# Packed values in both layers of a two-layer attention kernel, with new queue orders

## The chip, the cores and the metric

The kernel runs on one core of a Trainium2 chip. The metric is the device time of one execution in microseconds (us), lower is better. TensorE is called PE below, VectorE DVE, ScalarE ACT, GpSimd POOL; SyncE (SP) issues the DMAs.

## The reference

Input x is 8 x 1024 tokens of width 512, the context 8 x 64 rows of width 512. Layer 0 is a Perceiver layer, layer 1 a causal cross attention; both have 16 heads of 32:

```python
q, k, v = heads(x @ Wq + bq), heads(ctx @ Wk + bk), heads(ctx @ Wv + bv)
x = x + (softmax(q @ k.T / sqrt(32)) @ v) @ Wo + bo
x = x + gelu(x @ W1 + b1) @ W2 + b2                      # width 2048
Q, K, V = relu(x @ Wq1.T + bq), relu(ctx @ Wk1.T + bk), relu(ctx @ Wv1.T + bv)
s = where(key_mask == 0 or key > query, NEG, Q @ K.T / sqrt(32))
out = (softmax(s) * query_mask) @ V + x
out = gamma * (out - mean) / (std + 1e-8) + beta
```

With 64 context rows the causal mask cuts only the first 64 queries of each batch.

## The kernel before

**Numbers in two parts.** The matmuls read fp32r, and each operand is split into a rounded high part and a low rest (`_hi`, `_lo`). A product is hi x hi + hi x lo + lo x hi, three matmuls. ACT makes the high parts, DVE or POOL the low ones.

**Tiles and phases.** The 8192 tokens are 16 tiles of 512. Phase one (`second` is false) runs the first layer's attention (tile `a`) and the first half of the MLP (tile `m`), phase two the second half of the MLP and the second layer's attention. In each period of the main loop (`over_periods`, line 49) one attention tile and one MLP tile are interleaved; in phase two `m` is one ahead of `a`. Half of the tiles, those with `a.u == 0`, start a batch and take the causal mask in phase two. There is an opening (context keys and values, tile 0), a passage between the phases (no attention) and a closing (attention of tile 31).

**Order.** All order is written by hand: each engine has its own `body` and works strictly in that order, with semaphores between them. PE's `body` is at line 1442: `first(j)` makes one group of 128 hidden rows (12 matmuls), `then(g)` one output group of the MLP (12), `queries(c)` a chunk of 4 heads' queries (12), `score(c)` its scores (12 of 256 columns), `turn(c)` the 8 transposes of the probabilities, `values(c)` probabilities times values, `turn_out(b)` 4 transposes of the result for the layer norm.

**The attention chain of a chunk.** ACT presets the scores bank with the key mask (phase two, `preset`, line 627); PE adds the scores; DVE's `shift` (multiply and add of the causal mask where `a.u == 0`, row maximum, subtract) frees the one scores buffer; ACT's `exps` takes the exponential; DVE's `invert` sums and inverts; POOL's `normalise` (434) multiplies; PE turns; ACT's `high_probs` and DVE's `low_probs` split. Each chunk uses slot `c % 2` of its buffers.

**Values.** In phase one they are packed: `v_cols` holds, per group e of two heads, 64 columns of high and 64 of low parts, high ones first for e = 0 and last for e = 1, in one stationary matrix. So two matmuls (pT_hi, pT_lo) per e give both in bank `acc[:, e]`, on the two halves of the partitions, and 4 matmuls serve a chunk. ACT's `low_parts` (line 652) copies the other half across to `o_part`, DVE adds. Both banks are taken by each chunk. In phase two `v_hl` keeps the parts apart: 6 matmuls per chunk into one bank, `acc[:, c % 2]`, and one DVE add onto `x_res`.

**MLP banks.** `mlp` has two banks used in turn: `first(6)` waits until gelu(4) has read its bank, `first(5)` until `add_mlp(3)` has. Exp and gelu are in different function tables of ACT, and each change is a table load; the compiler puts it in. Per period there are two.

**Opening.** PE alternates the context's projections (`kv_group(g)`) with tile 0's attention. ACT's `rectify(g)` and `high_kv(g)`, POOL's `low_kv(g)` and SP's `store_kv(g)` carry each projection to DRAM through two slots, `g % 2`; `high_kv(g)` waits until the store of group g - 2 has landed.

## Time and profile before

| | us |
|---|---|
| three runs | 2552.41, 2558.79, 2559.28 (median 2558.79) |
| profiled execution | 2556.97, its span 2555.2 |
| PE busy | 2485.1 (97%), 12232 matmuls |
| DVE, ACT, POOL busy | 1401.1 (55%), 1213.1 (47%), 952.5 (37%) |
| mean clock of PE | 0.994 of 2.4 GHz |

The profile is one execution. A timeline row gives the start of an instruction, its length, the engine, the line, what it writes and reads, and in brackets the idle time of the engine before it with what ended it. A matmul overlaps its neighbours, so PE's pace is the distance of starts, not the length shown.

### The profile page before, as it was taken

How to read it: one execution, taken by the hardware profiler on the slowest of the kernel's cores; microseconds unless marked ns; L12 is line 12 of the kernel's file. 1: busy time of each engine (PE TensorE's matmuls, PEld its weight loads, DVE VectorE, ACT ScalarE, POOL GpSimd, SP SyncE). 2: the span in 40 equal slices, each digit the busy share in tenths (PEclk: the TensorE clock that was granted, in tenths of full speed). 3: DMA queues.
4: the chain of work that ended last, by engine and by line, in shares of the span. 5: the costliest groups of instructions: out<-in, count | busy, mean ns of one | idle time of the engine just before them, and what ended most of it. 6: DMA issues, size and time to landing. Idle time of an engine off the chain costs nothing.

```text
span 2555.2 us, 34124 instructions
## 1 busy us (share of the span) xinstructions
PE 2485.1 (97%) x12232; PEld 2076.9 (81%) x12232; DVE 1401.1 (55%) x2000; ACT 1213.1 (47%) x1766; POOL 952.5 (37%) x670
## 2 busy tenths in 40 slices
PE   8899999999999999999999999999999999999996
PEld 7688888888888888888878888888888888888885
DVE  6556554565545655456532656555565655556556
ACT  5544444444344443444433455445545554554554
POOL 5532222322323223232222244544444454444445
PEclk9899999999999999999999999999999999999998
DMA  6612222112221122210252111121211111121200
GB/s 228 214 29 72 87 87 82 29 61 86 86 82 40 50 86 86 82 56 34 71 167 93 50 57 35 57 68 66 74 66 59 37 63 55 66 74 66 75 17 34
DMA packets 150894, 187.12 MB, mean 73 GB/s; under 512 B 58032, under 2 KB 66480, under 8 KB 150832
## 3 DMA queue, kind: packets, MB, share of 16 engines
q1 hardware_dynamic: 150832, 186.30, 22.1%
q8 instruction: 38, 0.62, 0.1%
q14 instruction: 24, 0.20, 0.0%
HBM read 110.25 MB, written 75.76 MB: 73 GB/s over the span
## 4 chain that ended last, share of the span: by engine, by line
PE 85%; DVE 7%; ACT 3%; issue 2%; POOL 1%; DMA 1%; SPq 0%; DVEq 0%; ACTq 0%
PE mlp L1283 26%; PE mlp L1305 23%; PE acc L1332 12%; PE acc L1426 7%; PE turned L1382 4%; PE acc L1400 3%; DVE row_max L957 2%; PE scores L1364 2%; DVE probs L959 2%; PE scores L1368 2%; PE scores L1366 2%; PE acc L1408 1%; PE acc L1409 1%; PE acc L1439 1%; ACT g_full L686 1%
## 5 line engine op out<-in xcount | busy, mean ns | idle before, releaser
L434 POOL TENSOR_TENSOR probs<-probs,row_inv 128x1024 f32<-128x1024 f32 x126 | 240.1, 1905 | 747.5 <-DVE row_inv L980 531.7
L920 DVE TENSOR_TENSOR g_lo<-g_full,g_hi 128x512 fp32r<-128x512 f32 x256 | 212.3, 830 | 473.5 <-ACT g_hi L692 473.5
L686 ACT ACTIVATE g_full<-mlp,bias 128x512 f32<-128x512 f32 x256 | 176.1, 688 | 311.5 <-PE mlp L1283 311.3
L625 ACT ACTIVATE probs<-probs 128x1024 f32<-128x1024 f32 x126 | 133.5, 1060 | 355.5 <-DVE probs L959 355.5
L934 DVE TENSOR_TENSOR x_res<-mlp,x_res 128x512 f32<-128x512 f32 x192 | 132.2, 689 | 214.9 <-PE mlp L1305 214.5
L451 POOL TENSOR_TENSOR xo_lo<-x_res,xo_hi 128x512 fp32r<-128x512 f32 x64 | 82.7, 1293 | 347.7 <-ACT xo_hi L700 347.7
L1283 PE MATMUL mlp<-h_hi,w1b_hi 128*128 128x512 f32 x512 | 205.1, 401 | 5.6 <-DVE x_res L934 5.6
L1332 PE MATMUL acc<-xo_hi,wq_hi 128*128 128x512 f32 x512 | 201.3, 393 | 4.0 <-DVE k_lo L1129 2.8
L1305 PE MATMUL mlp<-g_hi,w2b_hi 128*128 128x512 f32 x512 | 203.9, 398 | 0.3
L1283 PE MATMUL mlp<-h_hi,w1a_hi 128*128 128x512 f32 x512 | 201.1, 393 | 2.7 <-ACT g_full L686 2.7
L1283 PE MATMUL mlp<-h_hi,w1a_lo 128*128 128x512 f32 x512 | 200.3, 391 | 0.0
L1305 PE MATMUL mlp<-g_hi,w2a_hi 128*128 128x512 f32 x512 | 199.8, 390 | 0.3
L1305 PE MATMUL mlp<-g_lo,w2b_hi 128*128 128x512 f32 x512 | 200.0, 391 | 0.0
L1305 PE MATMUL mlp<-g_hi,w2b_lo 128*128 128x512 f32 x512 | 200.0, 391 | 0.0
L1283 PE MATMUL mlp<-h_lo,w1a_hi 128*128 128x512 f32 x512 | 200.0, 391 | 0.0
L1283 PE MATMUL mlp<-h_hi,w1b_lo 128*128 128x512 f32 x512 | 199.9, 390 | 0.0
L1283 PE MATMUL mlp<-h_lo,w1b_hi 128*128 128x512 f32 x512 | 199.8, 390 | 0.0
L1332 PE MATMUL acc<-xo_lo,wq_hi 128*128 128x512 f32 x512 | 199.7, 390 | 0.0
L1305 PE MATMUL mlp<-g_lo,w2a_hi 128*128 128x512 f32 x512 | 199.6, 390 | 0.0
L1305 PE MATMUL mlp<-g_hi,w2a_lo 128*128 128x512 f32 x512 | 199.5, 390 | 0.0
L1332 PE MATMUL acc<-xo_hi,wq_lo 128*128 128x512 f32 x512 | 199.2, 389 | 0.0
L968 DVE TENSOR_REDUCE row_sum<-probs 128x16 f32<-128x1024 f32 x126 | 153.5, 1218 | 66.5 <-ACT probs L625 66.5
(183 smaller groups left out, 5974.9 us busy)
## 6 DMA issues: line engine op xcount, KB each, us to landing
x_in<-in_xT SPq DMA_DIRECT2D x16, 1024.0 KB, 7.1
x_res<-in_xT SPq DMA_DIRECT2D x16, 1024.0 KB, 12.4
x_hi_scratch<-h_hi SPq DMA_DIRECT2D x16, 1024.0 KB, 9.1
x_lo_scratch<-h_lo SPq DMA_DIRECT2D x16, 1024.0 KB, 11.1
y_scratch<-x_res SPq DMA_DIRECT2D x16, 1024.0 KB, 4.6
h_hi<-x_hi_scratch SPq DMA_DIRECT2D x16, 1024.0 KB, 5.2
h_lo<-x_lo_scratch SPq DMA_DIRECT2D x16, 1024.0 KB, 7.6
x_res<-y_scratch SPq DMA_DIRECT2D x16, 1024.0 KB, 5.2
```

What stands on the lines that cost most here:

```text
L434: pool.tensor_tensor(p3, p3, row_inv[:, c % 2].unsqueeze(2).to_broadcast([P, HEADS, S]), ALU.mult).then_inc(probs_ready, 1)
L451: pool.tensor_tensor(xo_lo[:, c], x_res[:, m.u, c], xo_hi[:, c], ALU.subtract).then_inc(x2_lo_made, 1)
L625: act.activation(probs_of(a, c), probs_of(a, c), ACT.Exp, scale=SCALE).then_inc(exp_made, 1)
L686: act.activation(g_full[:, j % 2], mlp[:, j % 2], ACT.Gelu_apprx_tanh, bias=b1[:, JH * second + j:JH * second + j + 1]).then_inc(gelu_made, 1)
L920: dve.tensor_tensor(g_lo[:, j % 4], g_full[:, j % 2], g_hi[:, j % 4], ALU.subtract).then_inc(g_lo_made, 1)
L934: dve.tensor_tensor(x, mlp[:, g % 2], x, ALU.add).then_inc(y_made, 1)
L968: dve.tensor_reduce(row_sum[:, c % 2], p3, AX_X, ALU.add).then_inc(sum_made, 1)
L1283: mm = pe.matmul(mlp[:, j % 2], w[:, j, c], x[:, c], start=(i == 0), stop=(i == 11))
L1305: mm = pe.matmul(mlp[:, g % 2], w[:, j, c * P:(c + 1) * P], x[:, jj], start=(i == 0), stop=(i == 11))
L1332: mm = pe.matmul(acc[:, c % 2], w[:, k, c * P:(c + 1) * P], x[:, k], start=(i == 0), stop=(i == 11))
L1382: mm = pe.transpose(turned[:, e, b * P:(b + 1) * P], probs_of(a, c)[:, at_col:at_col + P], ident[:])
L1426: mm = pe.matmul(acc[:, c % 2], w[:, k, c * P:(c + 1) * P], x[:, k], start=(i == 0), stop=(i == 11))
```

## The change

The second phase uses `v_cols` and the packed product too: 4 matmuls per chunk into both banks, then two half-height adds onto `x_res` (`add_banks`), ACT's `low_parts` and one full add (`add_parts`). `v_hl`, its clearing on POOL (`v_rezeroed`) and its late load are gone; the first values of layer 1 are loaded as soon as `v_cols` is free. In the last tile (`closes`) odd chunks use the banks of `mlp`. The orders on all engines are new in several places: `preset` of chunk 1 ahead of `exps(0)`, `high_probs(0)` ahead of `queries(3)` in phase two, `add_mlp(3)` ahead of `shift(3)`, `values(1)` behind `first(6)`, the transposes of the result behind `then(6)` and `then(7)` in place of `then(5)` and `then(6)`; in phase one `queries(2)` ahead of `score(1)` and `low_queries(2)` ahead of `shift(1)`; in the opening `low_parts` and `high_probs` ahead of `rectify` and `high_kv`, and stores 10 and 11 ahead of two loads. The diff, cut (declarations, POOL's order in the opening and its clearing left out; indentation halved; a hunk is headed by its line in the kernel before):

```diff
@@ -222 @@
+def value_bank(a, e, c):
+  return mlp[:, e] if closes(a) and c % 2 else acc[:, e]
@@ -252 @@
 for part in range(2):
-  if layer:
-    col = (2 * e + g) * HD
-    dst = v_hl[g * S:(g + 1) * S, part, :, e, col:col + HD]
-  else:
-    col = (2 * (part ^ e) + g) * HD
-    dst = v_cols[g * S:(g + 1) * S, :, e, col:col + HD]
-  sp.dma_start(dst.bitcast(F32), src[e, g][:, part]).then_inc(v_loaded, 16)
+  col = (2 * (part ^ e) + g) * HD
+  sp.dma_start(v_cols[g * S:(g + 1) * S, :, e, col:col + HD].bitcast(F32),
+        src[e, g][:, part]).then_inc(v_loaded, 16)
@@ -317 @@
 sp.dma_start(x_res[:, 0], x0_dram[:, :, columns(0)]).then_inc(res_loaded[0], 16)
+for g in range(10, 12):
+  store_kv(g)
 sp.dma_start(x_in[:], x0_dram[:, :, columns(1)]).then_inc(x_loaded, 16)
...
 sp.dma_start(w2a_raw[0][:], w2v[:, 0:4]).then_inc(w2a_loaded[0], 16)
-for g in range(10, 13):
-  store_kv(g)
+store_kv(12)
 sp.wait_ge(t_ready, 8)
@@ -361 @@
 following = next_keys(second, a)
-if following is not None and not (a.fixed and a.n == NT - 1):
+if following is not None:
   sp.wait_ge(v_ready, 4 * a.n + 4)
@@ -370 @@
     sp.dma_start(wq1_raw[:], io["wq1"].rearrange("(c p) n -> p c n", p=P)).then_inc(late_loaded, 16)
-    sp.wait_ge(v_rezeroed, 1)
-    load_v(*following)
 if a is None:
@@ -657 @@
 rows, other = halves(e)
-act.activation(o_part[rows, c % 2], acc[other, e], ACT.Copy).then_inc(o_part_made, 1)
+act.activation(o_part[rows, c % 2], value_bank(a, e, c)[other], ACT.Copy).then_inc(o_part_made, 1)
@@ -731 @@
   split_high(w1[1][0], w1_raw[1], 2, w1_hi_made)
+preset_next(second, a, 0)
 exps(a, 0)
-preset_next(second, a, 0)
 queries(second, a, 2)
...
 preset_next(second, a, 1)
+high_probs(a, 0)
 if second:
   queries(second, a, 3)
-high_probs(a, 0)
 exps(a, 2)
@@ -746 @@
 gelu(second, m, 4)
-if not second:
-  low_parts(a, 0)
+low_parts(a, 0)
 gelu(second, m, 5)
...
 gelu(second, m, 6)
-if not second:
-  low_parts(a, 1)
+low_parts(a, 1)
 high_probs(a, 3)
 gelu(second, m, 7)
+low_parts(a, 2)
 if not second:
-  low_parts(a, 2)
   if a is None:
@@ -775 @@
   return
+low_parts(a, 3)
 x2_high(m, 0)
 x2_high(m, 1)
+x2_high(m, 2)
 outputs(a, 0)
 outputs(a, 1)
-x2_high(m, 2)
+x2_high(m, 3)
+preset_next(second, a, 3)
 outputs(a, 2)
 outputs(a, 3)
-x2_high(m, 3)
-preset_next(second, a, 3)
@@ -845 @@
 exps(a, 3)
+low_parts(a, 0)
 rectify(10)
-low_parts(a, 0)
+high_probs(a, 2)
 values(a, 0)
 rectify(11)
-high_probs(a, 2)
 high_kv(10, kv_masked, 3)
 low_parts(a, 1)
+high_probs(a, 3)
+values(a, 1)
 high_kv(11, kv_masked, 4)
-values(a, 1)
-high_kv(12, kv_masked, 5)
-high_probs(a, 3)
 low_parts(a, 2)
...
 values(a, 2)
-high_kv(13, kv_masked, 6)
 low_parts(a, 3)
+high_kv(12, kv_masked, 5)
 values(a, 3)
 high_w1(1)
+high_kv(13, kv_masked, 6)
 high_kv(14, kv_masked, 7)
@@ -893 @@
 high_probs(a, 1)
+low_parts(a, 0)
 for b in range(QB):
...
 high_probs(a, 2)
+low_parts(a, 1)
 high_probs(a, 3)
+low_parts(a, 2)
+low_parts(a, 3)
 for b in range(QB):
@@ -987 @@
-def values(second, a, c):
+def values(a, c):
+  if a is None:
+    return
+  n = 4 * a.n + c
+  wait(dve, o_lo_made, n - 1)
+  for e in range(2):
+    rows, other = halves(e)
+    dve.wait_ge(o_part_made, 2 * n + e + 1)
+    dve.tensor_tensor(o_full[rows, c % 2], acc[rows, e], o_part[rows, c % 2], ALU.add).then_inc(v_added, 1)
+def add_banks(a, c):
   if a is None:
...
   x = x_res[:, a.u, c]
-  if second:
-    if c == 0:
-      dve.wait_ge(sum_step, 3 * (a.n - NT) + 3)
-    dve.wait_ge(v_ready, n + 1)
-    dve.tensor_tensor(x, acc[:, c % 2], x, ALU.add).then_inc(v_done, 1)
-  else:
-    wait(dve, o_lo_made, n - 1)
-    for e in range(2):
-      rows, other = halves(e)
-      dve.wait_ge(o_part_made, 2 * n + e + 1)
-      dve.tensor_tensor(o_full[rows, c % 2], acc[rows, e], o_part[rows, c % 2], ALU.add).then_inc(v_added, 1)
+  if c == 0:
+    dve.wait_ge(sum_step, 3 * (a.n - NT) + 3)
+  dve.wait_ge(v_ready, n + 1)
+  for e in range(2):
+    rows, other = halves(e)
+    dve.tensor_tensor(x[rows], value_bank(a, e, c)[rows], x[rows], ALU.add).then_inc(v_added, 1)
+def add_parts(a, c):
+  if a is None:
+    return
+  n = 4 * a.n + c
+  x = x_res[:, a.u, c]
+  dve.wait_ge(v_added, 2 * n + 2)
+  dve.wait_ge(o_part_made, 2 * n + 2)
+  dve.tensor_tensor(x, x, o_part[:, c % 2], ALU.add).then_inc(v_done, 1)
@@ -1073 @@
 invert(second, a, 0)
-shift(second, a, 1)
 if not second:
   low_queries(a, 2)
+shift(second, a, 1)
 invert(second, a, 1)
@@ -1085 @@
 low_probs(a, 1)
+if second:
+  add_mlp(second, m, 3)
 shift(second, a, 3)
-add_mlp(second, m, 3)
+if not second:
+  add_mlp(second, m, 3)
 invert(second, a, 3)
...
 low_hidden(m, 4)
-values(second, a, 0)
-low_hidden(m, 5)
-if second:
-  values(second, a, 1)
-low_probs(a, 2)
-low_hidden(m, 6)
 if not second:
-  values(second, a, 1)
-low_probs(a, 3)
-low_hidden(m, 7)
-if not second:
-  values(second, a, 2)
+  values(a, 0)
+  low_hidden(m, 5)
+  low_probs(a, 2)
+  low_hidden(m, 6)
+  values(a, 1)
+  low_probs(a, 3)
+  low_hidden(m, 7)
+  values(a, 2)
   add_mlp(second, m, 4)
-  values(second, a, 3)
+  values(a, 3)
   add_mlp(second, m, 5)
@@ -1113 @@
   return
-values(second, a, 2)
+add_banks(a, 0)
+low_hidden(m, 5)
+low_probs(a, 2)
+add_parts(a, 0)
+low_hidden(m, 6)
+add_banks(a, 1)
+low_probs(a, 3)
+add_parts(a, 1)
+low_hidden(m, 7)
+add_banks(a, 2)
+add_parts(a, 2)
 add_mlp(second, m, 4)
-values(second, a, 3)
+add_banks(a, 3)
+add_parts(a, 3)
 add_mlp(second, m, 5)
 add_mlp(second, m, 6)
+add_mlp(second, m, 7)
 block_stats(a, 0)
 block_stats(a, 1)
-add_mlp(second, m, 7)
 block_stats(a, 2)
@@ -1186 @@
 shift(False, a, 3)
+invert(False, a, 3)
+values(a, 0)
 mask_keys(10)
-invert(False, a, 3)
-values(False, a, 0)
+low_probs(a, 2)
 mask_keys(11)
-low_probs(a, 2)
-values(False, a, 1)
+values(a, 1)
+low_probs(a, 3)
 sum_values(12)
-low_probs(a, 3)
-values(False, a, 2)
+values(a, 2)
 sum_values(13)
-values(False, a, 3)
+values(a, 3)
 dve.wait_ge(kv_ready, 12)
@@ -1231 @@
 low_probs(a, 1)
-values(True, a, 0)
+add_banks(a, 0)
+add_parts(a, 0)
 invert(True, a, 3)
-values(True, a, 1)
 low_probs(a, 2)
+add_banks(a, 1)
+add_parts(a, 1)
 low_probs(a, 3)
-values(True, a, 2)
-values(True, a, 3)
+add_banks(a, 2)
+add_parts(a, 2)
+add_banks(a, 3)
+add_parts(a, 3)
 for b in range(QB):
@@ -1389 @@
   pe.wait_ge(v_loaded, 128 * a.half + 128)
-if second:
-  if c < 2:
-    pe.wait_ge(q_read, n + 3)
+if c == 0:
+  pe.wait_ge(q_read, n + 4)
+elif closes(a):
+  if c == 1:
+    pe.wait_ge(shifted, 4 * a.n + 4)
   else:
-    pe.wait_ge(v_done, n - 4 * NT - 1)
-  i = 0
-  for e in range(2):
-    for part, x in ((0, pT_hi), (0, pT_lo), (1, pT_hi)):
-      mm = pe.matmul(acc[:, c % 2], v_hl[:, part, c, e], x[:, c % 2, e], start=(i == 0), stop=(i == 5))
-      i += 1
+    pe.wait_ge(v_added, 2 * n - 2)
+    pe.wait_ge(o_part_made, 2 * n - 2)
 else:
-  if c == 0:
-    pe.wait_ge(q_read, n + 4)
-  else:
-    pe.wait_ge(v_added, 2 * n)
-  for e in range(2):
-    pe.matmul(acc[:, e], v_cols[:, c, e], pT_hi[:, c % 2, e], start=True, stop=False)
-    mm = pe.matmul(acc[:, e], v_cols[:, c, e], pT_lo[:, c % 2, e], start=False, stop=True)
+  pe.wait_ge(v_added, 2 * n)
+  if second:
+    pe.wait_ge(o_part_made, 2 * n)
+for e in range(2):
+  bank = value_bank(a, e, c)
+  pe.matmul(bank, v_cols[:, c, e], pT_hi[:, c % 2, e], start=True, stop=False)
+  mm = pe.matmul(bank, v_cols[:, c, e], pT_lo[:, c % 2, e], start=False, stop=True)
 mm.then_inc(v_ready, 1)
@@ -1462 @@
 else:
+  queries(second, a, 2)
   score(second, a, 1)
-  queries(second, a, 2)
   then(second, m, 1)
@@ -1475 @@
 first(second, m, 5)
+turn(second, a, 2)
+first(second, m, 6)
 if second:
   values(second, a, 1)
-turn(second, a, 2)
-first(second, m, 6)
 turn(second, a, 3)
@@ -1496 @@
 then(second, m, 5)
+then(second, m, 6)
 turn_out(a, 0)
 turn_out(a, 1)
-then(second, m, 6)
+then(second, m, 7)
 turn_out(a, 2)
 turn_out(a, 3)
-then(second, m, 7)
```

## Rows read from the trace of the kernel before

**Rows 1.** The page, part 4: shares of the chain that ended last, by engine.

```profile
PE 85%; DVE 7%; ACT 3%; issue 2%; POOL 1%; DMA 1%; SPq 0%; DVEq 0%; ACTq 0%
```

**Rows 2.** Windows (bounds: length, busy us, clock): opening; masked, unmasked, first-phase period.

```profile
62.74:94.32 31.58, 20.29 (x78) 16.12 (x76) 15.24 (x21) 15.89 (x25) 16.69 (x13) 0.78 0.86 290
1981.21:2056.54 75.33, 72.84 (x370) 60.94 (x368) 43.34 (x70) 37.45 (x54) 34.07 (x24) 1.00 0.16 57
...
2056.54:2129.03 72.49, 72.47 (x369) 60.92 (x368) 39.88 (x62) 37.51 (x54) 34.12 (x24) 1.00 0.21 65
504.90:584.10 79.20, 78.81 (x386) 65.98 (x385) 42.95 (x56) 35.92 (x54) 22.89 (x18) 1.00 0.19 66
```

**Rows 3.** Waits of PE: us in total, times, longest us.

```profile
PE scores L1364 <- ACT scores L633: 14.1, 16, 1.0
PE acc L1408 <- DVE o_full L1005: 11.3, 2, 6.8
```

**Rows 4.** Timelines (start, us, what, [idle before <-releaser]) of SP, ACT, PE, passage.

```profile
1303.24 8.71 SPq L261 DMA_DIRECT2D v_hl<-v_scratch  x8
...
1322.18 1.03 ACT L633 ACTIVATE scores<-neg 128x1024 f32<-128x1024 f32 x1 [12.77 <-DMA neg<-neg_scratch]
...
1327.46 0.50 PE L1283 MATMUL mlp<-h_hi,w1a_hi 128*128 128x512 f32 x1 [2.70 <-ACT g_full L686]
```

**Rows 5.** Groups of instructions (count, busy us, mean ns), the second phase's values.

```profile
L1400 PE MATMUL acc<-pT_hi,v_hl 128*128 128x512 f32 x256 | 90.3, 394 | 3.9 <-DVE pT_lo L987 3.9
```

**Rows 6.** Timeline of PE, masked tile.

```profile
1986.65 0.39 PE L1332 MATMUL acc<-xo_hi,wq_hi 128*128 128x512 f32 x1
...
1989.37 0.39 PE L1283 MATMUL mlp<-h_hi,w1b_hi 128*128 128x512 f32 x1
...
2006.39 0.36 PE L1364 MATMUL scores<-k_hl,q_hi 128*128 128x256 f32 x1 [0.84 <-ACT scores L633]
...
2010.66 1.04 PE L1382 MATMUL turned<-ident,probs 128*128 128x128 f32 x8
...
2023.18 0.36 PE L1364 MATMUL scores<-k_hl,q_hi 128*128 128x256 f32 x1 [0.95 <-ACT scores L633]
```

**Rows 7.** Timeline of ACT, the same tile.

```profile
2000.06 1.28 ACT L625 ACT_TABLE_LOAD   x1
2004.27 1.06 ACT L625 ACTIVATE probs<-probs 128x1024 f32<-128x1024 f32 x1 [2.93 <-DVE probs L959]
...
2030.10 1.28 ACT L686 ACT_TABLE_LOAD   x1
2031.39 0.69 ACT L686 ACTIVATE g_full<-mlp,bias 128x512 f32<-128x512 f32 x1
```

**Rows 8.** Timeline of ACT, closing.

```profile
2505.06 1.01 ACT L633 ACTIVATE mlp<-neg 128x1024 f32<-128x1024 f32 x1
...
2507.90 1.28 ACT L625 ACT_TABLE_LOAD   x1
```

**Rows 9.** Timeline of POOL, the masked tile.

```profile
2007.24 1.91 POOL L434 TENSOR_TENSOR probs<-probs,row_inv 128x1024 f32<-128x1024 f32 x1 [3.81 <-DVE row_inv L977]
```

**Rows 10.** Timelines of ACT and DVE: half copies, half add, pT_lo pair.

```profile
561.85 1.21 ACT L660 ACTIVATE o_part<-acc 64x512 f32<-64x512 f32 x2
...
562.48 0.68 DVE L1005 TENSOR_TENSOR o_full<-acc,o_part 64x512 f32<-64x512 f32 x1
...
2024.39 1.28 DVE L987 TENSOR_TENSOR pT_lo<-turned,pT_hi 128x512 fp32r<-128x512 f32 x2
```

**Rows 11.** Timeline of ACT, the unmasked tile.

```profile
2078.66 1.06 ACT L625 ACTIVATE probs<-probs 128x1024 f32<-128x1024 f32 x1 [1.99 <-DVE probs L959]
```

**Rows 12.** Timeline of DVE, first phase.

```profile
539.73 0.75 DVE L912 SCALAR_TENSOR_TENSOR q_lo<-acc,bias,q_hi 128x512 fp32r<-128x512 f32 x1 [1.70 <-ACT q_hi L619]
```

**Rows 13.** Timeline of ACT, opening.

```profile
84.60 0.63 ACT L810 ACTIVATE kv_hi<-kv_full 128x512 fp32r<-128x512 f32 x1 [7.91 <-DMA k_scratch<-kv_lo]
```

**Rows 14.** Tile k_scratch, opening: the stores' issue to landing.

```profile
DMA to landing us min/median/max: 3.6/4.8/9.2
```

10 lines of the change are left out of this document (3 added, 7 removed).

## The prediction

> **What bounds the kernel now.** Read first the shares of the chain that ended last: 85% is TensorE (PE) [rows 1]. So a change pays only where it removes matmuls or idle time of PE. Then a period of each kind, by its bounds: a second-phase period whose tile takes the causal mask lasts 75.33 us with PE busy 72.84, the other kind 72.49 with 72.47, a first-phase one 79.20 with 78.81 [rows 2]. PE is thus idle 2.49, 0.02 and 0.39 us. The waits of PE name the largest recurring releaser: the score matmuls wait 16 times, 14.1 us in all, for ScalarE's (ACT's) copy of the mask into the scores bank, the preset [rows 3]. Outside the periods, 11.3 us idle lie in one stretch of the opening (31.58 less 20.29), with a mean clock of 0.78 [rows 2], and 2.70 us at the passage between the phases [rows 4].
>
> **Matmuls removed.** The second phase's values spend 6 matmuls per chunk: line 1400 has 256 with pT_hi and, by the code, 128 with pT_lo [rows 5]. Packed, they are 4. A group of 12 starts 2.72 us before the next (1986.65 to 1989.37), 0.227 each [rows 6]. That is 2 x 4 chunks x 0.227 = 1.81 us per tile, 29.0 for 16 tiles. The rest of the sum asks what becomes of it.
>
> **Masked tile, first half.** I walk each engine's queue in the new order with old durations. shift(0) ends at 2004.23, as the Exp starting at 2004.27 shows [rows 7]. The preset (1.01, [rows 8]) now goes first: 4.27 to 5.28. score(1) started at 6.39 after 0.84 idle [rows 6], 1.0 by starts, so it was due at 5.4; now it starts at 5.43. That gives 0.96. But the Exp table load, 1.28 us, ran at 2000.06, in the wait for shift(0) [rows 7]. It is placed right ahead of its Exp: in the closing a preset and a Relu ran after the last gelu and the load only at 2507.90, behind them [rows 8]. So it now stands behind the preset, uncovered: load 5.30 to 6.58, exps(0) to 7.65, against 5.33 before. From the Exp's end the row sum, reciprocal and product took 1.91 to the start of POOL's normalise at 7.24, and that 1.91 more [rows 9]; now it ends at 11.4. turn(0) began at 10.66, 4.27 after score(1) [rows 6], so PE is there at 9.7: a new wait of 1.7 us. Behind it DVE's queue has invert(0) ahead of shift(1), which ends 1.2 later (12.8), and exps(1), invert(1), add_mlp(1), low_probs(0) follow. What catches up is ACT's high_probs(0), now ahead of queries(3): low_probs(0) ends at 17.45 and shift(2) near 20.9, against 21.03. So exps(2) and preset(3) end at 22.86 and score(3) starts at 23.0, against 23.18 [rows 6]. Two of the old stalls (0.84 and 0.95) have been turned into one; the first half gains 0.2.
>
> At this place the Trainium skill bears on the case. First the rows: the load before the gelus starts at 2030.10 and takes 1.28, and gelu(4) starts at 2031.39; nothing lies between [rows 7]. The Trainium skill's page "ScalarE: Activation LUTs", section "What ACT_TABLE_LOAD costs", puts a switch at about 2.66 us, a drain of 1.38 included. By it, as an estimate, the load behind the preset would cost 1.38 more in each of 15 periods, 20.7 in all.
>
> **Masked tile, second half.** The third stall, first(5) waiting for add_mlp(3) behind shift(3), goes: 2.49 less 0.84 and 0.95 is 0.70, with 0.17 of a slow restart. add_mlp(3) is ahead now and done at 26.1, before first(5) at 28.15. But shift(3) ends at 29.4, exps(3) at 30.5, and the gelu load again follows (1.28), so gelu(4), 0.69 long, ends at 32.5; it was at 2031.39 to 2032.08 [rows 7] and nobody waited, since values(1) stood ahead of first(6). Now PE wants first(6) at 31.67: 0.9 lost. Next turn(3) needs low_probs(2). ACT has g_hi(4), the new low_parts(0) (1.21, [rows 10]), gelu(5) and g_hi(5) and then high_probs(2); DVE's pair takes 1.28 [rows 10], its first half ends at 37.0, and PE wants turn(3) at 36.3: 0.8 lost over both halves. The later waits just hold: values(1) at 35.4 needs the bank read at 35.1, values(2) at 40.8 needs 40.0, values(3) at 44.4 needs 44.4. Net: -0.2 -0.87 -1.81 +0.88 +0.84 = -1.2 (with unrounded ends -1.23).
>
> **Unmasked tile.** exps(0) started at 2078.66 [rows 11]. Preset to 79.7, load to 81.0, exps(0) to 82.05, normalise to 85.8; turn(0) starts at 85.85 where PE is free at 84.9: 0.95, of which 0.63 is left at score(3), since shift(1) has no mask. shift(3) is 2 us less pressed and first(6) and turn(3) find their inputs. Net +0.63 -1.81 and 0.1 of small leads = -1.29. Eight masked and seven unmasked periods: 9.8 + 9.0 = **18.9 us less**.
>
> **New additions.** A chunk gets two half-height adds (0.68 one, [rows 10]), one full SBUF add (not in the trace with these operands; between 0.68 and the 1.29 that such an add takes elsewhere on POOL; I take 0.69, DVE's own near relative) and two half copies on ACT (1.21). DVE was busy 43.34 of 75.33 [rows 2]; it takes 5.5 more per tile, ACT 4.8. In the walk above all of it lies beside matmuls. At the full add's other end it lies in front of low_probs and add_banks: 0.6 each, perhaps 1.2 a tile, 18 us dearer. The transposes of the result go behind then(6) and then(7): v_done is there at 47.7 for turn_out(0) at 50.8, the copies out for turn_out(2). The next queries need the banks 5.4 after them, and ACT is through with x2_high(3), preset and outputs(2, 3) by 2.9. Cost nothing; if that cover were gone, up to 3 us a period less 2.7 of slack, so 0.3.
>
> **First phase.** The 0.39 idle (0.55 by starts) at score(1) [rows 2] goes, as queries(2) stands ahead. But shift(1) on DVE now stands behind low_queries(2) and the later scores: 1.3 later, and with it exps(2) and ACT's queries(3) behind that; q_lo(3), 0.75 long from 539.73 [rows 12], goes 1.03 later and ends at 541.5. score(3), wanted at 540.9, starts at 541.56; before 541.52. The gain is eaten: 0.04 x 15 = **0.6 us more**. Bounds per period: -0.55 (nothing late) and +0.3.
>
> **Opening.** PE waited twice for o_full, 11.3 in all, 6.8 the longer [rows 3]. values(1) waited since low_parts(0) stood behind rectify(10); it is ahead now, and 4.5 us go. values(3) waited since high_probs(3) stood behind high_kv(12), which waited 7.91 us for the store of group 10 [rows 13], queued behind the loads of x_in and w2. That store now issues first and high_kv(12) comes three steps later: 6.8 go. What is late next: high_kv(10), ahead of low_parts(1), waits for the store of group 8, issued at 66.8; at the median of 4.8 to landing [rows 14] that is 71.6, so values(2) starts near 74.3 where PE is free at 70.8 (3.5 lost). Then the stores of group 12 (some 86.5) hold add_attention(0) and project(2) by about 1.5. By the walk first(0) of tile 0 starts at 97.4 against 107.97. I take **10 less**; bounds 5 (a second wait of this size) and 13.
>
> **Passage.** ACT waited 12.77 us for the mask's load, until 1322.18; ahead of that load on SP were 8 value loads, issued over 8.71 us from 1303.24 [rows 4]. They go ahead of the weights' loads, into a free time, and no clearing of v_hl is needed. The 5 MB of weights still fill the rings, so the mask lands about 2 earlier, first(6) starts at 1325.4 rather than 1327.46 [rows 4], and the slow clock after this idle costs less: **3.5 less**, bounds 1 and 4.5.
>
> **Closing.** Tile 31 has the adds on the path, as DVE is never idle long there: add_banks(0) and add_parts(0), 2.0 for 0.68, ahead of invert(3), the same for the last chunk, less 2 matmuls in each of two waits: **1.9 more**, bounds 0 and 4.
>
> **Sum.** -18.9 +0.6 -10 -3.5 +1.9 = -29.9. The profiled execution took 2556.97 (span 2555.2): 2527.1. It lies 1.8 below the median of the runs, 2558.79, and inside their range; I forecast **2528**.
>
> **Rivals.** (a) The load is covered after all (hoisted ahead of the preset). For it: both loads run in a wait today; against: [rows 8]. Then turn(0) waits 0.4 or nothing, a masked period gains 2.5 and an unmasked 2.0: 34 in place of 18.9, 2513. Chance 0.12. (b) Opening and passage give half, as one more landing is late: +7, and the first half of a masked tile loses 0.2 more: 2537. Chance 0.17. (c) Behind the preset the load is followed by a flush of its own length, 1.28 in 15 periods: 19.2 more, 2547. Against: gelu(4) starts right behind its load [rows 7]. Chance 0.05. The drain on the Trainium skill's page named above is of this kind. (d) Slower: the waits of values(1) to (3) for both readers of the bank. Place: DVE's queue between low_hidden(4) and add_mlp(5). Today these chunks alternate between two banks; packed, each chunk takes both, and my margins are 0.3, 0.8 and 0.0. If all 5.5 us of added DVE work lay on the path: 15 x 5.5 = 82, giving 2609. It decides from 2.0 a tile (29.9 / 15). Against: DVE is 42% idle and the first phase runs this scheme with 0.39 idle. Chance 0.07. (e) The change doesn't do what it says: period as before, only the opening's part: 2545 to 2555. Chance 0.04, mostly no change. Mine: 0.55.
>
> About 0.3% (7.7 us) is what a measurement of this kernel can tell from no change. Faster than that: 0.55 + 0.12 + 0.17 + 0.05 = 0.89; within 0.04; slower 0.07. The range 2511 to 2547 takes in (a), (b) and nearly (c), and the full add's dearer end.
>
> **What would show it.** Right: an Exp load starting as preset(1) ends; turn(0) idle 1.7 and 0.95 us on POOL's normalise; no idle at score(1); periods near 74.1 and 71.2; first(6) and turn(3) idle only in masked tiles; first phase still 79.2 with its idle at score(3) on q_lo; first(0) near 97; 128 fewer matmuls. Wrong: periods of the second phase under 73 and 70.6 (load covered), or idle at values(1) to (3) on v_added (d).

## The result and the profile after

The changed kernel takes **2552.4 us** (median of 9 runs, 2549.4 to 2554.4) against 2558.3 of the kernel before in the same measurement: a ratio of 0.998, with a 95% interval of 0.9972 to 0.9989. It is faster, by 3 to 7 us, and not by the 30 forecast; 2552.4 lies above the range of 2511 to 2547 too. The profiled execution took 2553.3, its span is 2551.4 (before 2556.97 and 2555.2).

The chain of waits that ended last (page, part 4) was 85% PE [rows 1]. Now:

```profile
PE 51%; issue 20%; POOL 16%; DVE 9%; ACT 3%; DMA 1%; POOLq 0%; SPq 0%; DVEq 0%; ACTq 0%
```

"Issue" is time in which the engine waited for nothing that the profile shows. POOL's share, 1% before, says that the chain now leaves PE in places that recur. The windows (bounds: length, PE, PE weight loads, DVE, ACT, POOL busy with counts, PE clock, DMA share, GB/s) are those of [rows 2] and two more: values(0) to first(0) of tile 0; masked, unmasked and first-phase period; start of the last period to the end.

```profile
64.82:106.30 41.48, 34.27 (x141) 26.97 (x140) 22.29 (x29) 21.60 (x33) 30.83 (x22) 0.92 0.74 245
1975.20:2050.34 75.14, 71.82 (x364) 59.25 (x362) 47.95 (x79) 42.13 (x62) 33.64 (x24) 1.00 0.16 56
2050.34:2122.20 71.86, 70.97 (x364) 59.41 (x362) 44.66 (x71) 42.34 (x62) 33.68 (x24) 1.00 0.21 66
503.83:583.24 79.41, 78.82 (x386) 66.07 (x385) 43.10 (x56) 35.85 (x54) 22.90 (x17) 1.00 0.19 66
...
2416.20:2551.41 135.21, 105.37 (x531) 86.58 (x529) 92.73 (x153) 72.20 (x106) 64.82 (x46) 0.92 0.09 32
```

A masked period is 0.2 shorter than before and has 3.3 us of PE idle (75.14 less 71.82) where it had 2.5. An unmasked one had no idle and has 0.9. By the starts of the first MLP group of each period, the span's 3.8 us come out as follows:

| stretch | before | after | difference | forecast |
|---|---|---|---|---|
| start to first(0) of tile 0 | 107.97 | 106.30 | -1.7 | -10 |
| first phase, 15 periods | 1189.0 | 1191.4 | +2.4 | +0.6 |
| passage | 93.4 | 88.9 | -4.4 | -3.5 |
| second phase, 14 periods | 1034.2 | 1029.5 | -4.7 | -17.7 |
| last period and closing | 130.6 | 135.2 | +4.6 | +0.7 |

(The forecast's -18.9 is split here: -17.7 for 14 periods, and the last one's -1.2 with the closing's +1.9.) The opening's row hides something: the part ahead of values(0), which the change does not touch, ended at 61.84 before and anywhere from 61.6 to 64.9 in the profiles below. From values(0) on the opening took 46.1 in the one profile of before and 39.1 to 43.0 with the changed opening, so the change is worth 3 to 7 there.

The waits of PE (us in total, times, longest). Before, the preset led with 14.1 [rows 3]; that row is gone, and these recur in its place:

```profile
PE turned L1408 <- POOL probs L430: 23.8, 17, 3.1
PE scores L1390 <- DVE q_lo L909: 8.6, 15, 0.6
...
PE acc L1432 <- issue: 5.1, 8, 0.7
PE mlp L1309 <- ACT g_full L680: 4.4, 8, 0.6
```

The row with "issue" is values(1) in the masked tiles: the view names no releaser, but by the code it waits for add_banks(0), and the run with add_banks(0) moved up takes the wait away.

**Masked tile.** Timelines of ACT, PE, POOL and DVE (start, length, engine, line, what; in brackets the idle before, with its releaser):

```profile
1998.47 1.03 ACT L627 ACTIVATE scores<-neg 128x1024 f32<-128x1024 f32 x1 [4.31 <-DVE probs L956]
1999.52 1.28 ACT L619 ACT_TABLE_LOAD   x1
2000.81 1.06 ACT L619 ACTIVATE probs<-probs 128x1024 f32<-128x1024 f32 x1
...
2005.93 1.06 PE L1408 MATMUL turned<-ident,probs 128*128 128x128 f32 x8 [1.87 <-POOL probs L430]
...
2026.82 0.50 PE L1309 MATMUL mlp<-h_hi,w1b_hi 128*128 128x512 f32 x1 [0.58 <-ACT g_full L680]
...
2026.59 1.90 POOL L430 TENSOR_TENSOR probs<-probs,row_inv 128x1024 f32<-128x1024 f32 x1 [4.04 <-DVE row_inv L974]
...
2027.46 1.58 DVE L917 TENSOR_TENSOR g_lo<-g_full,g_hi 128x512 fp32r<-128x512 f32 x1 [0.94 <-ACT g_hi L686]
2028.97 1.40 DVE L1007 TENSOR_TENSOR x_res<-acc,x_res 64x512 f32<-64x512 f32 x2
...
2030.47 0.47 PE L1432 MATMUL acc<-pT_hi,v_cols 128*128 128x512 f32 x1 [0.63 <-issue]
...
2031.87 1.25 PE L1408 MATMUL turned<-ident,probs 128*128 128x128 f32 x8 [0.24 <-DVE pT_lo L984]
```

The Exp load stands uncovered between preset and Exp, as forecast; it was at 2000.06 in the wait for shift(0) before [rows 7]. The four waits of PE are turn(0), first(6), values(1) and turn(3). values(1) was not forecast to wait: low_hidden(4) takes 1.58 instead of 0.69, beside POOL's normalise(3), so add_banks(0) ends at 2030.37 and values(1) starts right behind it.

**Opening, first phase, closing** (timelines of PE, DVE, POOL and ACT):

```profile
77.27 0.47 PE L1432 MATMUL acc<-pT_hi,v_cols 128*128 128x512 f32 x1 [3.10 <-DVE o_full L995]
...
84.38 3.25 DVE L1224 TENSOR_TENSOR w1a_lo<-w1a_raw,w1a_hi 128x2048 fp32r<-128x2048 f32 x1
...
85.44 3.31 POOL L435 TENSOR_TENSOR xo_lo<-o_full,xo_hi 128x512 fp32r<-128x512 f32 x1
...
88.80 0.50 PE L1450 MATMUL acc<-xo_hi,wo_hi 128*128 128x512 f32 x1 [1.84 <-POOL xo_lo L435]
...
93.82 0.63 ACT L803 ACTIVATE kv_hi<-kv_full 128x512 fp32r<-128x512 f32 x1 [6.48 <-DMA v_scratch<-kv_lo]
...
96.38 0.77 PE L1450 MATMUL acc<-xo_hi,wo_hi 128*128 128x512 f32 x1 [2.27 <-DVE x_res L1025]
...
539.06 0.67 ACT L613 ACTIVATE q_hi<-acc,bias 128x512 fp32r<-128x512 f32 x1
...
539.76 0.75 DVE L909 SCALAR_TENSOR_TENSOR q_lo<-acc,bias,q_hi 128x512 fp32r<-128x512 f32 x1 [1.70 <-ACT q_hi L613]
...
540.66 0.36 PE L1390 MATMUL scores<-k_hl,q_hi 128*128 128x256 f32 x1 [0.59 <-DVE q_lo L909]
...
2493.29 0.50 PE L1358 MATMUL acc<-xo_hi,wq_hi 128*128 128x512 f32 x1 [2.00 <-ACT out_sb L703]
...
2535.90 1.42 DVE L1016 TENSOR_TENSOR x_res<-x_res,o_part 128x512 f32<-128x512 f32 x1
...
2537.37 3.47 PE L1463 MATMUL acc<-ident,x_res 128*128 128x128 f32 x16 [4.38 <-DVE x_res L1016]
```

The q_hi at 539.06 stands right behind exps(2), which ran from 538.09. In the opening PE's three waits (3.10, 1.84, 2.27) are all its idle time. Behind the last two it ran at the lower of its two clock levels: the starts of matmuls lie 0.43 apart in place of 0.23 for 3.6 and 3.5 us (from 89.6 and from 96.4), which costs, as an estimate from these distances, 3.3 us.

The wait for a store's landing (7.91 at high_kv(12) before [rows 13]) stands at high_kv(14) now, 6.48 long, for group 12: its store was issued at 85.5 behind x_in and w2, and landed at 93.7.

### The profile page after: what moved, and what is told of

The parts are those of the page before. It is cut to its first block, busy times and chain, and to the rows that moved or that the text cites. A ratio compares the mean times of both kernels' runs of the same rounds, so it can differ in the third digit from the quotient of the medians.

```text
span 2551.4 us, 34311 instructions
## 1 busy us (share of the span) xinstructions
PE 2467.0 (97%) x12104; PEld 2054.5 (81%) x12104; DVE 1482.2 (58%) x2128; ACT 1288.8 (51%) x1894; POOL 947.1 (37%) x669
## 4 chain that ended last, share of the span: by engine, by line
PE 51%; issue 20%; POOL 16%; DVE 9%; ACT 3%; DMA 1%; POOLq 0%; SPq 0%; DVEq 0%; ACTq 0%
PE mlp L1309 17%; PE mlp L1331 13%; PE acc L1450 7%; PE acc L1358 6%; POOL probs L430 3%; POOL out_sb L465 2%; POOL q_lo L443 2%; POOL out_sb L467 2%; POOL xo_lo L447 2%; DVE row_max L954 2%; DVE probs L956 2%; PE acc L1432 2%; PE turned L1408 1%; PE acc L1433 1%; DVE pT_lo L984 1%
## 5 line engine op out<-in xcount | busy, mean ns | idle before, releaser
L917 DVE TENSOR_TENSOR g_lo<-g_full,g_hi 128x512 fp32r<-128x512 f32 x256 | 203.2, 795 | 415.9 <-ACT g_hi L686 415.5
```

What stands on the lines that cost most here:

```text
L917: dve.tensor_tensor(g_lo[:, j % 4], g_full[:, j % 2], g_hi[:, j % 4], ALU.subtract).then_inc(g_lo_made, 1)
```

## The experiments

All times are medians; the changed kernel is 2552.4. A kernel's own profile gives its periods. Edits are against the changed kernel. Where two kernels differ by under 4 us, their intervals overlap, and the traces decide. A profile's time up to values(0) varies from 61.6 to 64.9 whatever the edit, so 3 us of any difference may be that. "Masked" and "unmasked" are period lengths, 75.14 and 71.86 in the changed kernel.

### The table load

```diff
+if second and a is not None:
+    act.activation(warm[:], ones[:, 0:1], ACT.Exp)    # one column
 preset_next(second, a, 0)
 exps(a, 0)
```

> The changed kernel (2552.4 us), with one addition: in the second phase ScalarE executes an Exp of one column, of no use to the result, ahead of the preset of chunk 1, so that the Exp table is loaded while ScalarE waits for shift(0). Nothing else differs. My theory: the load behind the preset is the 1.28 us that turn(0) waits for. Then turn(0)'s wait on POOL's normalise (2.03 us by starts in a masked period, 1.05 in an unmasked one) falls to about 0.75 and to nothing: 8 x 1.28 + 7 x 1.05 = 17.6 us less, 2535; between 2533 and 2542, as some of it may be eaten at score(3), first(6) or turn(3), whose inputs come down the queues of VectorE and ScalarE. Rival A: VectorE's queue (invert(0), then shift(1)) and not the load sets turn(0): then nothing changes, 2550 to 2554. Rival B: what is gained at turn(0) is given back in full at score(3) or first(6), because the chain of chunks 2 and 3 is bound by VectorE: 2548 to 2553 with turn(0) without a wait.

**2530.0** (ratio 0.9894, 0.9879 to 0.9909), below the 2533 to 2542 that I gave. The load now runs in the wait for shift(0), and the windows of a masked and an unmasked period are shorter by 1.42 and 1.15. Timeline of ACT, then the windows:

```profile
1980.63 1.28 ACT L730 ACT_TABLE_LOAD   x1
1981.93 0.20 ACT L730 ACTIVATE warm<-ones 128x1 f32<-128x1 f32 x1
1984.93 1.03 ACT L627 ACTIVATE scores<-neg 128x1024 f32<-128x1024 f32 x1 [2.80 <-DVE probs L959]
```

```profile
1961.67:2035.39 73.72, 71.82 (x363) 59.29 (x362) 47.96 (x79) 42.24 (x63) 33.65 (x24) 1.00 0.16 57
2035.39:2106.10 70.71, 70.71 (x363) 59.48 (x362) 44.68 (x71) 42.58 (x63) 33.72 (x24) 1.00 0.21 67
```

The Exp follows the preset at 1985.89. turn(0) starts 0.90 us after the matmul ahead of it in a masked tile (2.26 before the edit), 0.24 in an unmasked one (1.27). 8 x 1.42 + 7 x 1.15 = 19.4 of the 22.4 come from the periods. Both rivals fall: nothing was given back later.

The other way to cover it is to put the order back:

```diff
-preset_next(second, a, 0)
 exps(a, 0)
+preset_next(second, a, 0)
```

> The changed kernel with one order of the second phase back as it was: ScalarE runs exps(0) ahead of the preset of chunk 1, so that the Exp table is again loaded in the wait for shift(0). My theory: the new order cost the cover of that load and won the early preset; undone alone, turn(0)'s wait goes in both kinds of tiles (2.03 and 1.05 us) and score(1)'s wait for the preset comes back (0.85 more in a masked tile, 0.1 in an unmasked one). Part of the net 1.2 of a masked tile is lost at score(3), as in the kernel before. Masked periods 73.9 to 74.9 (75.05 now), unmasked 70.9 (71.84 now): 8 to 16 us less than 2552.4, 2536 to 2545, which is above the 2530 of the run that covers the load and keeps the preset early. Rival: the early preset is worth as much as the load costs: 2550 to 2555.

**2533.2** (0.9892 to 0.9922), 19.2 less. Masked 73.72, unmasked 70.98: below the range that I gave, as score(3) does not wait again. The wait for the preset is back at score(1), 0.84 as in [rows 6], and turn(0) has none. So one swapped pair of lines of the change cost 19 us. The early preset is worth something only together with the early load: 0.27 in each unmasked period (70.98 to 70.71) and nothing in a masked one, 2 us in all; the medians differ by 3.2.

### The new orders of the second phase

```diff
-preset(1); exps(0); ...; high_probs(0); queries(3)                       # ScalarE
+exps(0); preset(1); ...; queries(3); high_probs(0)
-add_mlp(3); shift(3)                                                     # VectorE
+shift(3); add_mlp(3)
-turn(2); first(6); values(1); turn(3)                                    # TensorE
+values(1); turn(2); first(6); turn(3)
-then(5); then(6); turn_out(0); turn_out(1); then(7); turn_out(2); turn_out(3)
+then(5); turn_out(0); turn_out(1); then(6); turn_out(2); turn_out(3); then(7)
```

> The changed kernel with the packed values kept, but every order of the second phase's body as in the kernel before (preset(1) behind exps(0), high_probs(0) behind queries(3), add_mlp(3) behind shift(3), values(1) ahead of turn(2), transposes of the result behind then(5) and then(6)); opening, first phase and passage as changed. It tells what the new orders of the second phase bring by themselves. My theory: the old waits (score(1) 1.0, score(3) 1.1, first(5) 0.9 in a masked tile) come back, the ones at turn(0) and first(6) go, and values(1), now right behind first(5), waits for add_banks(0), which needs gelu(4), low_parts(0) and low_hidden(4) ahead of it: about 3 us in each masked period and 1 in an unmasked one. Less the 1.8 us of matmuls that stay removed: about 8 x 1 + 7 x 0.5 over the changed kernel, 2558 to 2572. Rival: the new orders bring nothing and cost what the load costs at turn(0): then this kernel is faster than the changed one, 2540 to 2548.

**2625.1** (1.0240 to 1.0271), 73 slower than the changed kernel and 67 than the one before, where I had put 2558 to 2572: the waits of rival (d), priced at 2609, exist in the old order. Masked 79.29, unmasked 77.70. Its waits of PE, and the window of the unmasked period:

```profile
PE acc L1431 <- DVE x_res L1009: 46.8, 15, 3.1
PE scores L1389 <- ACT scores L627: 14.1, 16, 1.0
PE mlp L1308 <- DVE x_res L933: 10.6, 15, 1.2
```

```profile
2091.70:2169.40 77.70, 74.37 (x361) 61.46 (x360) 45.41 (x70) 42.44 (x62) 34.15 (x24) 0.96 0.20 61
```

The old waits came back as expected (second row). values(1) waits 3.1 for add_banks(0) in every period, masked or not; I had put 1 for the unmasked. The third row is first(5), 0.45 longer by starts in a masked tile than in the kernel before and 0.36 long where it had none. Waits are not all of it. The granted clock is 0.98 and 0.96 in the two periods (1.00 in the changed kernel), and PE's busy time 1.4 and 3.4 us longer for the same matmuls: behind the 3.1 us wait of values(1) at 2143.47 the next starts lie 0.43 apart. Over the 14 periods PE is busy 1033.1 us in place of 1000.6, so some 32 of the 69 us lost there go with the lower clock, and the rest are idle time. What follows: packed values in the old order are slower than unpacked ones, and the new orders together are worth 4 to 6 us a period, clock included. Which of the five moves brings how much was not told apart, but for the transposes of the result:

Of the same edit the last two lines of the diff alone, with ScalarE's and VectorE's steps around them:

> The changed kernel with the transposes of the result back behind then(5) and then(6), with ScalarE's and VectorE's steps around them as before. My theory: add_parts(3) ends 0.3 us or more ahead of the end of then(5) in the changed kernel, so the old place costs no wait in a period, and the wait of 2.0 us of the closing's first queries for the copy of the result goes: 2550 to 2551. Rival: turn_out(0) waits 0.5 to 1 us in each period for the last add of the packed values: 2558 to 2565.

**2550.4** (0.9966 to 0.9984). The periods did not change (75.13 and 71.87), so the move of the transposes bought nothing in them. The 2.0 at the closing's first queries went, but POOL's queue held the next steps, as in the kernel before (0.9 at xo_lo, 0.3 at x_sum, 1.2 at q_lo by starts), and with a clock of 0.87 in the last stretch it took 136.6, not less. So the gain of 2 is neither shown nor excluded by this run.

### Two operands in SBUF beside POOL

```diff
+add_banks(a, 0)
 low_hidden(m, 4)
-add_banks(a, 0)
```

> The changed kernel with one order changed: in the second phase VectorE runs add_banks(0) (one operand in PSUM) ahead of low_hidden(4) (both operands in SBUF), instead of behind it. My theory: low_hidden(4) takes 1.58 instead of 0.69 us in a masked tile only because it runs beside POOL's normalise(3) and both read SBUF; add_banks(0) with its PSUM operand isn't slowed beside it. Then add_banks(0) ends some 1.5 earlier, values(1) starts without its wait of 0.8, low_hidden(4) is back near 0.69, and a masked period is 0.5 to 0.8 shorter: 4 to 6 us less, 2546 to 2549. Rival A: any VectorE add beside POOL takes that long; then add_banks(0) takes about 1.6 and values(1) waits as before, 2552. Rival B: the 0.8 reappears as a longer wait of turn(3), since low_probs(2) stands behind the same work: 2551 to 2553 with values(1) without a wait.

**2544.4** (0.9937 to 0.9964), below the 2546 to 2549 that I gave. Masked 74.77, unmasked 71.54, 5.2 us over all periods; this profile also reached values(0) 3.0 sooner, which is not the edit's. Timelines of DVE and POOL, and of PE at turn(3):

```profile
2018.30 1.41 DVE L1007 TENSOR_TENSOR x_res<-acc,x_res 64x512 f32<-64x512 f32 x2
2018.38 1.91 POOL L430 TENSOR_TENSOR probs<-probs,row_inv 128x1024 f32<-128x1024 f32 x1 [4.04 <-DVE row_inv L974]
2019.74 1.09 DVE L917 TENSOR_TENSOR g_lo<-g_full,g_hi 128x512 fp32r<-128x512 f32 x1
...
2023.33 0.93 PE L1409 MATMUL turned<-ident,probs 128*128 128x128 f32 x5 [0.81 <-DVE pT_lo L984]
```

The two half adds, one operand of each in PSUM, take 0.70 each beside normalise(3). low_hidden(4) is longer only by what it still overlaps. values(1) has no wait. 0.6 of the 0.8 came back at turn(3) in masked tiles (rival B, in part).

The opening gave the clean pair for this mechanism:

```diff
-store_kv(10..11); load x_in, tri, neg, w2a[0]; store_kv(12)     # SyncE, in short
+store_kv(10..12); load x_in, tri, neg, w2a[0]
-high_kv(10, kv_masked, 3); low_parts(a, 1); high_probs(a, 3)    # ScalarE
+low_parts(a, 1); high_probs(a, 3); high_kv(10, kv_masked, 3)
-w1a_lo[0:4]; sum_values(14)                                     # VectorE
+sum_values(14); w1a_lo[0:4]
```

> The changed kernel with three steps of the opening moved: SyncE issues the stores of group 12 ahead of the loads of x_in and w2, ScalarE runs low_parts(1) and high_probs(3) ahead of high_kv(10), and VectorE runs sum_values(14) ahead of its part of w1a_lo (3.25 us long, beside POOL's xo_lo of 3.31). My theory: the change's expected 10 us of the opening did not all come because the wait for a store's landing only moved from group 10 to groups 8 and 12. With these three steps values(2) does not wait 3.1 us for o_full, project(0) not 1.8 for xo_lo, project(2) not 2.3 for x_res behind the store of group 12. From values(0) to the first MLP group of tile 0 it was 39.9 to 41.5 us in four profiles of the changed opening (46.1 before); now 34 to 36. Time 5 to 6 less than 2552.4: 2545 to 2549. Rival: the landings are late as the queues are full by then (eight loads of w1 and the w2 loads), whatever the order: the time stays within 1.5 us of 2552.4.

**2550.5** (0.9961 to 0.9983), above the 2545 to 2549 that I gave, while values(0) to first(0) fell from 41.5 to 34.0 us as expected. The first period then took 85.1 in place of 80.1. Timelines of POOL, DVE and PE there:

```profile
100.56 9.75 POOL L424 TENSOR_TENSOR xo_lo<-x_in,xo_hi 128x512 fp32r<-128x512 f32 x4
...
103.42 5.77 DVE L1233 TENSOR_TENSOR w2a_lo<-w2a_raw,w2a_hi 128x2048 fp32r<-128x2048 f32 x2 [0.80 <-ACT w2a_hi L868]
...
110.36 0.80 PE L1357 MATMUL acc<-xo_hi,wq_hi 128*128 128x512 f32 x1 [2.31 <-POOL xo_lo L424]
```

The same with one wait more:

```diff
+dve.wait_ge(x_lo_made, 8)                 # POOL's xo_lo of tile 1 first
 for part in range(2): w2a_lo ...
```

> The opening of the run with three moved steps (2550.5), with one wait more: VectorE starts the low parts of w2 only once POOL has made all four low parts of the next tile's input. The same instructions of the same sizes, but no longer beside each other. In that run the opening was 7.5 us shorter, but TensorE then waited 4.1 us inside the first queries for POOL's xo_lo, whose instructions took 3.31 us each beside VectorE's w2a_lo (2.50 and 3.35), where they take 1.3 alone. My theory: both read two operands from SBUF and share what reads them; apart, xo_lo takes 1.3, w2a_lo 1.9, the wait in the first queries goes, and the first period lasts 80 in place of 85.1: 4 to 5 us less than that run, 2544 to 2547. Rival A: the slow instructions have another reason (the DMAs that land in SBUF at that time): xo_lo still takes over 2 us. Rival B: w2a_lo, now later, is late for then(0): 2550.

**2544.3** (0.9936 to 0.9963), first period 79.7. The same instructions, apart:

```profile
99.57 5.70 POOL L424 TENSOR_TENSOR xo_lo<-x_in,xo_hi 128x512 fp32r<-128x512 f32 x4
...
105.30 4.49 DVE L1234 TENSOR_TENSOR w2a_lo<-w2a_raw,w2a_hi 128x2048 fp32r<-128x2048 f32 x2 [3.70 <-POOL xo_lo L424]
```

9.75 and 5.77 became 5.70 and 4.49 with nothing changed but their overlap, and a wait *added* to VectorE made the kernel 6 us faster, 5.4 of them in the first period. Rival A falls by its own sign: each xo_lo takes under 2 us. The first two still take 1.48 and 1.75, beside other work of VectorE.

The closing, where the last question was what its adds cost:

```diff
-affine(a.n - 1, b)
+affine(a.n - 1, b, 1)       # one column of 512
```

> The changed kernel, but in the closing POOL's last scale and shift of tile 30 work on one column of 512 (so this part of the result is left out); every wait and signal stays. It takes away what POOL does beside the last adds of tile 31. My theory: add_parts(1) to (3) took 0.93, 1.33 and 1.42 us in the changed kernel because they ran beside those instructions and both read two operands from SBUF; with POOL idle they take 0.69, and the last two, which stand on the chain to the last transposes, give 1.4 us: the stretch from the start of the last period to the end falls from 135.2 to about 133.8 us, and the time by 1 to 2, 2550.5 to 2551.5. Rival: their length comes from somewhere else (the half copies that ScalarE writes into o_part at the same time): they stay above 0.9 and the stretch stays at 135.

**2549.0** (0.9952 to 0.9979). The edit leaves part of the result out and is a test only. The two adds that took 1.33 and 1.42 now take 0.69 each; the first, in the timeline of DVE:

```profile
2529.54 0.69 DVE L1016 TENSOR_TENSOR x_res<-x_res,o_part 128x512 f32<-128x512 f32 x1
```

The last stretch is 134.0 us, 1.2 less, near the 1.4 that the two adds gave up. The stretch alone would show little: with the closing unchanged it took from 135.2 to 137.0 in other profiles. So some 1.2 of the closing's loss is these adds.

The closing in another order altogether:

```diff
-then(6); turn_out(0), (1); then(7); turn_out(2), (3)             # last period
+turn_out(0), (1); then(6); turn_out(2), (3); then(7)
-root; low_queries(0); ...; normalise(1) to (3); affine(0) to (3)   # POOL
+low_queries(0); root; ...; affine(0); normalise(1); affine(1); normalise(2), (3); affine(2), (3)
-add_banks(0); add_parts(0); invert(3)                              # VectorE
+invert(3); add_banks(0); add_parts(0)
-values(2); turn(3)                                                 # TensorE
+turn(3); values(2)
+standardise(0), (1) ahead of exps(0), (2), (3) ahead of exps(2)    # ScalarE
```

> The changed kernel with the closing reordered: in the last period alone the transposes of the result stand behind then(5) and then(6) again; in the closing ScalarE standardises tile 30 in its idle time ahead of exps(0) and exps(2) and not ahead of high_probs(2), POOL's scale and shift of tile 30 stand in its idle gaps between the normalises and not beside the adds of tile 31, its first low_queries ahead of the square root, VectorE runs invert(3) ahead of the adds of chunk 0, and TensorE turn(3) ahead of values(2). My theory: the changed kernel's closing is 2.7 us longer than forecast because its adds of two SBUF operands (0.93, 1.33 and 1.42 us in place of 0.69) run beside POOL, because invert(3) stands behind 2.0 us of adds, and because the first queries wait 2.0 us for the result's banks. Together 4 to 6 us less: 2546 to 2549. Rival: the slow clock of the closing's idle stretches and POOL's queue set the pace, as the run with only the transposes moved back suggests (its tail was 136.6 us against 135.2, though the wait of 2.0 was gone): 2550 to 2553.

**2549.5** (0.9957 to 0.9981); the last stretch 133.9, 1.3 less, at a clock of 0.91. The forecast of 4 to 6 failed. The wait for the last add fell from 4.4 to 2.2, but PE now waits for POOL's q_lo and xo_lo, and 17 us in one piece ran at the lower clock level (0.50 from 2522.5 to 2539).

### The first phase

```diff
-low_queries(a, 2); shift(False, a, 1)
+shift(False, a, 1); low_queries(a, 2)
```

> The changed kernel with one order of the first phase back as it was: VectorE runs shift(1) ahead of low_queries(2). TensorE's new order (queries(2) ahead of score(1)) stays. My theory: in the changed kernel low_queries(2) holds shift(1) back, and that lateness runs on through exps(2) and ScalarE's queries(3) to q_lo(3), for which score(3) waits 0.6 us in each of 15 periods. With shift(1) first, q_lo(2) is still made in time for score(2) (it stands behind then(1) and turn(0)), and neither score waits: periods fall from 79.40 to 78.8 or 79.0 us, 15 x 0.4 to 0.6 = 6 to 9 us less than the changed kernel's 2552.4, 2543 to 2546. Rival A: the wait of score(3) comes from TensorE's own earlier arrival and not from shift(1): the period stays at 79.4, 2552. Rival B: score(2) now waits for q_lo(2) in place of score(3) for q_lo(3): also 2550 to 2553, with the wait at score(2).

**2551.0** (0.9964 to 0.9984), periods 79.37: my theory fell, rival A holds. With low_queries(2) out of its way shift(1) does not start sooner; it waits for PE's score(1), which now stands behind queries(2):

```profile
526.22 1.22 DVE L954 TENSOR_REDUCE row_max<-scores 128x16 f32<-128x1024 f32 x1 [1.24 <-PE scores L1394]
```

shift(2) ended at 535.50, PE was through with turn(1) at 537.3, and q_hi(3) was made only by 537.16, behind exps(2). So the next edit moves that step:

```diff
+if not second:
+    queries(second, a, 3)
 exps(a, 2)
 preset_next(second, a, 2)
-if not second:
-    queries(second, a, 3)
```

> The changed kernel with one order of the first phase changed: ScalarE's queries(3) (the high part of chunk 3's queries) stands ahead of exps(2) in place of behind it. My theory, after shift(1) was cleared of it: score(3) waits 0.63 us for q_lo(3), since ScalarE makes q_hi(3) only behind exps(2), which waits for shift(2) on VectorE (538.06, Exp to 539.15, q_hi(3) to 539.73, q_lo(3) to 540.51, score(3) at 540.66), although the queries were ready at 536.3. Ahead of exps(2), q_hi(3) is made some 2 us earlier, q_lo(3) ends behind shift(2) near 538.8, and score(3), wanted at 540.0, does not wait. The period falls from 79.39 to about 78.8: 15 x 0.6 = 9 us less, 2542 to 2545. Rival: exps(2), and so turn(2) or the gelus behind it, comes later and the wait only changes its name: 2550 to 2554.

**2537.2** (0.9908 to 0.9935), below the 2542 to 2545 that I gave. The window of a period, then the timeline of ACT:

```profile
496.13:574.75 78.62, 78.62 (x386) 66.04 (x384) 43.11 (x56) 36.05 (x54) 22.91 (x17) 1.00 0.19 67
```

```profile
528.79 0.69 ACT L613 ACTIVATE q_hi<-acc,bias 128x512 fp32r<-128x512 f32 x1 [3.16 <-PE acc L1358]
530.38 1.06 ACT L619 ACTIVATE probs<-probs 128x1024 f32<-128x1024 f32 x1 [0.91 <-DVE probs L956]
```

A period has no idle left. Of the 15.2 us 11.5 lie in the 15 periods; this profile also reached values(0) 3.2 sooner, which is not the edit's. ACT had this order in the kernel before too, but there PE's 0.39 idle [rows 2] stood at score(1) and score(3) did not wait:

```profile
525.92 0.39 PE L1364 MATMUL scores<-k_hl,q_hi 128*128 128x256 f32 x1 [0.39 <-DVE probs L959]
```

The change's queries(2) ahead of score(1) removes that wait, and the swap of queries(3) keeps it from coming back at score(3). The two were not tried apart.

### Masked tiles, and all together

```diff
-exps(3); gelu(4); low_parts(0); gelu(5); high_probs(2); gelu(6); low_parts(1)       # ScalarE, a.u == 0
+low_parts(0); exps(3); gelu(4); high_probs(2); gelu(5); low_parts(1); gelu(6)
-invert(3); low_hidden(4); add_banks(0); low_hidden(5); low_probs(2); add_parts(0)   # VectorE
+add_banks(0); invert(3); low_hidden(4); low_probs(2); add_parts(0); low_hidden(5)
-first(6); values(1); turn(3)                                                        # TensorE
+values(1); first(6); turn(3)
```

> The changed kernel with the early Exp load (as in the run with the Exp of one column, 2530.0), add_banks(0) ahead of low_hidden(4) in unmasked tiles, and in masked tiles alone a new order around chunk 3: ScalarE low_parts(0) ahead of exps(3), high_probs(2) ahead of gelu(5); VectorE add_banks(0) ahead of invert(3), low_probs(2) behind low_hidden(4); TensorE values(1) ahead of first(6). My theory: the waits left in a masked tile (0.6 at first(6) for the gelu behind the second table load, 0.8 at values(1) for the banks, 0.5 at turn(3) for pT_lo) are all waits for work that has room earlier: between shift(3) and exps(3) both ScalarE and VectorE are idle. So they go but for some 0.3, and a masked period falls from 73.62 to about 71.6, an unmasked one from 70.72 to 70.5: 8 x 2.0 + 7 x 0.2 = 17 less than 2530, 2511 to 2517. Rival: the chunk's chain through shift(3), exps(3), the table load and gelu(4) sets the pace whatever stands around it, and what goes at values(1) comes back at turn(3) for POOL's normalise(3), held up behind add_banks(0): 2522 to 2530.

**2515.9** (0.9824 to 0.9851), within the 2511 to 2517 expected; unmasked 70.44 as forecast, masked 72.13 for 71.6. The kernel also has the one-column Exp and, in unmasked tiles, add_banks(0) ahead of low_hidden(4) (not in the diff shown), so 14 us of it are to be set against 2530.0.

This and every edit that helped (the opening with its wait, queries(3) first, the closing) in one kernel:

> All that helped together: the early Exp load, the new orders of chunk 3 in masked tiles, add_banks(0) first in unmasked ones, queries(3) ahead of exps(2) in the first phase, the opening of the run with the two engines kept apart, and the reordered closing. If the gains add: 2515.9 less 9 (first phase) less 6 to 8 (opening) less 2 to 3 (closing): 2496 to 2501. If the opening's gain is eaten again by the landings of the weights, 2502 to 2508. A slower clock in stretches with more idle time could take some more.

**2495.6** (0.9747 to 0.9774), 57 us less than the changed kernel and 61 less than the one before. The windows of a masked and an unmasked period; one of the first phase takes 78.58:

```profile
1934.89:2007.01 72.12, 71.52 (x363) 59.24 (x362) 47.87 (x79) 42.17 (x63) 33.66 (x24) 1.00 0.17 58
2007.01:2077.45 70.44, 70.44 (x363) 59.59 (x362) 44.29 (x71) 42.61 (x63) 33.71 (x24) 1.00 0.22 67
```

Only the masked period has idle left, 0.6, most of it at turn(0). By the stretches of the profiles the gains add up: from values(0) to first(0) 7.6 less than in the changed kernel, the first phase 12.3, the second 32.0, the last stretch 4.5. One more order for that wait:

```diff
-turn(0); queries(3)           # TensorE, a.u == 0
+queries(3); turn(0)
-high_probs(0); queries(3)     # ScalarE
+queries(3); high_probs(0)
```

> The combined kernel (2495.6) with one more order in masked tiles: TensorE runs queries(3) ahead of turn(0), and ScalarE queries(3) ahead of high_probs(0). My theory: the last wait of over 0.5 us in the second phase is turn(0)'s for POOL's normalise, 0.65 by starts in each masked tile, because the chain of shift(0) with its mask, Exp, sum and normalise is that much longer than TensorE's work beside it; queries(3) is ready work of 2.7 us to put there. The masked period falls from 72.05 to 71.4 or 71.6: 8 x 0.5 = 4 to 5 us less, 2491 to 2492. Rival: low_probs(0) comes 2.7 us later and with it shift(2), the preset of chunk 3 and score(3), which then waits as it did before the change: 2495 to 2500.

**2498.4** (0.9752 to 0.9778): the rival holds. The wait at turn(0) is gone and has become two for the preset, so masked periods take 72.5, and the 2491 to 2492 that I gave did not come:

```profile
PE scores L1439 <- ACT scores L632: 4.5, 14, 0.4
```

## Why the prediction was wrong

The direction, the matmuls removed (1.8 a tile: from 1.36 to 0.91 per chunk), the passage (-4.4 for -3.5) and the place of nearly every wait were right. The time was not, and four steps failed.

**Steady second phase, 13.0 short.** *Masked, second half: "values(1) at 35.4 needs the bank read at 35.1", "the later waits just hold".* I had low_hidden(4) at 0.69 from its usual length; it takes 1.58 beside normalise(3), and the wait at values(1) is 0.8 by starts. The row was in the trace of the kernel before too, harmless there, as nobody waited behind it:

```profile
2032.78 1.58 DVE L920 TENSOR_TENSOR g_lo<-g_full,g_hi 128x512 fp32r<-128x512 f32 x1 [0.95 <-ACT g_hi L692]
```

*Masked, first half: "a new wait of 1.7 us"* is 2.03 by starts: its own terms put normalise's end at 11.47 and not 11.4, and POOL hands over to PE in 0.25 and not in 0.1. score(1), now unhindered, still waits 0.14, and score(3) starts 0.2 later in the period than before, not 0.2 sooner. turn(3) lost 0.6, less than the 0.84 forecast. In all a masked period gained 0.2, not 1.2. *Unmasked: "0.95, of which 0.63 is left at score(3)".* All of it is left, 1.05, and 0.3 at turn(3) behind. I had let the lateness of turn(0) be absorbed by a wait that an unmasked tile hardly has: 0.6, not 1.3. One masked period of 76.4, for its clock, adds the last 1.2.

**Opening, 8.3 short, of which some 3 are not the change's.** *"Then the stores of group 12 (some 86.5) hold add_attention(0)":* they landed at 93.7, and project(2) waited 2.3, not 1.5. I had moved the stores of 10 and 11 out from behind the loads and not seen that 12 stays behind them. project(0) waited 1.84, put at nothing, for an xo_lo of 3.31, again beside a VectorE instruction on two SBUF operands. And the walk had no term for the lower clock: the two stretches at that level cost some 3.3. Less 0.4 at values(2) this is about the 5.4 that is left.

**First phase, +2.4 for +0.6.** The place (score(3) on q_lo(3)) was right, the term 0.04 a period was mis-sized at a fourth of its size, 0.16. The lateness was right too: counted from the start of a period shift(1) starts 1.35 later than before (forecast 1.3) and q_lo(3) 1.10 (1.03); the rest is that score(3) starts 0.15 behind its end and not 0.06. Of the two reasons in *"shift(1) on DVE now stands behind low_queries(2) and the later scores"* only the second holds: with shift(1) first again, nothing changed. What let the lateness reach PE was queries(3) behind exps(2).

**Last period and closing, +4.6 for +0.7.** 1.0 is the last masked period's missing gain. *"The next queries need the banks 5.4 after them"* holds in every period but the last, which no MLP group follows: 2.0; but it stands in place of waits of 2.1 for POOL's low parts in the kernel before, so at most 0.4 of it is new. *"add_banks(0) and add_parts(0), 2.0 for 0.68, ahead of invert(3), the same for the last chunk"* was the term too small: from values(1) on PE waits 10.1 in place of 4.9, 4.4 of it for the last add (0.8 before), less the matmuls that are gone. The adds beside POOL are 1.2 of this. The clock was 0.92 against 0.94 before; the other parts were not told apart.

**Of the rivals.** (a), the load covered: it was the right thing to want, but 2530 and not 2513, as the other three waits were left. (b), 2537: the opening did give half, and the first half of a masked tile lost even 0.4 more, but not the passage, and it had no wait at values(1). (c), a drain behind the load: Exp starts 0.01 us after its load ends at 2000.80. The Trainium skill's page "ScalarE: Activation LUTs", section "What ACT_TABLE_LOAD costs", has 1.38 us more there; here the trace does not agree, and with the load covered the periods gained 1.42 and 1.15, near its 1.28. (d): the changed orders of the second phase are what kept it away. (e), at 0.04, has the time in its 2545 to 2555, but not the cause: the change does what it says, and what it gives is spent on new waits.

I weighed the preset's move at 0.2 gained per masked tile. Undone, it gave 19 us. The walk did find the uncovered load and its price; what I did not do is ask what the same walk gives with that one pair of lines swapped.

## What to carry to other kernels

An order written by hand should be walked with the durations that hold beside the neighbours it will have, not with the median: an instruction that was slow where nobody waited becomes a wait when work moves up to it. Where a table load has to come, an activation of one column puts it where the engine waits anyway. When a wait is removed, look for the first instruction of its engine that stands behind one not yet ready while its own input is (queries(3) behind exps(2)). Then walk the swapped order too: that pair gave some 12 us, while queries(3) ahead of turn(0) traded one wait for two.

## What the runs showed of the hardware

- A DVE instruction with both operands in SBUF and a POOL instruction that reads SBUF do not run at the same time: xo_lo 3.31 against 1.29 alone, two w2a_lo 5.77 against 4.49, low_hidden 1.58 against 0.69, while adds with one operand in PSUM keep their 0.70. The one that has to wait ends a little less than its own length after the other has ended: low_hidden(4) 0.55 after normalise(3), the xo_lo at 85.44 1.1 after the w1a_lo at 84.38. The Trainium skill says on the page "SBUF — State Buffer", section "Who interferes with whom", that a DVE instruction with two SBUF inputs contends with a GpSimd instruction that reads SBUF, and that the pair of ports they share is an exclusive lock. The trace agrees, with the numbers above.
- PE restarts slowly: the starts of a call of 12 matmuls spread over 2.49 to 2.52 us where the call follows other such matmuls, over 2.67 behind the wait of first(5) in the kernel before. Behind transposes they spread over 2.59 without any wait. So a wait costs some 0.15 more there than by its idle time, and by starts it is 0.16 longer to begin with (0.84 idle is 1.0).
- A wait can cost more than itself: behind the 1.9 us at turn(0) the granted clock fell once to 1.2 GHz, its lower level, from 1564 to 1568 us, and that masked period took 76.4 in place of 75.1. With a wait of 3.1 in every period the mean clock of the second phase's periods was 0.97.
